# Wide attentions: layer norm, values and attention in one block per layer

**Profile.** How to read it: one execution, slowest core, us unless ns; L and a number is a source line. 1 busy time by engine, 2 the same in 40 slices (tenths; PEclk the granted TensorE clock), 3 DMA queues, 4 the chain that set the end, 5 groups by cost and what they waited for, 6 DMA issues and landing times. The chain is left out here.

```text
span 2428.0 us, 33089 instructions
## 1 busy us (share of the span) xinstructions
PE 1945.9 (80%) x10220; PEld 1263.0 (52%) x10220; DVE 1646.1 (68%) x3044; ACT 1230.0 (51%) x2172; POOL 976.1 (40%) x1594
## 2 busy tenths in 40 slices
PE   6699999994999599984999975599579999974062
PEld 5355555553777334433777762488446555544061
DVE  3477777764999356645999964599467777755132
ACT  3466666653788345543555543255466666632030
POOL 0566666661221323322212100244167777750515
PEclk8799999996999779886999976699789999995596
DMA  3022222122210000002111000244112222220262
GB/s 121 21 32 28 27 30 31 27 25 61 74 63 18 9 1 1 1 1 70 50 58 37 18 1 5 78 143 130 30 14 34 34 34 34 34 23 1 70 198 62
DMA packets 119854, 104.80 MB, mean 43 GB/s; under 512 B 23740, under 2 KB 103287, under 8 KB 119543
## 3 DMA queue, kind: packets, MB, share of 16 engines
q1 hardware_dynamic: 116376, 94.61, 16.9%
q0 software_dynamic: 3328, 8.33, 1.1%
HBM read 74.36 MB, written 11.80 MB: 35 GB/s over the span
## 5 line engine op out<-in xcount | busy, mean ns | idle before, releaser
L756 ACT ACTIVATE probs_t<-p_ps 128x512 f32<-128x512 f32 (+3 forms) x512 | 257.7, 517 | 205.1 <-PE p_ps L655 191.6
L795 DVE TENSOR_REDUCE neg_max<-s_ps 128x1 fp32r<-128x512 f32 (+3 forms) x512 | 296.5, 579 | 75.2 <-PE s_ps L638 46.8
L1670 DVE TENSOR_TENSOR a_low_e<-weighed_e,a_high_e 128x512 fp32r<-128x512 f32 (+1 forms) x324 | 268.9, 830 | 0.3
L666 PE MATMUL o_ps<-probs_t,v 128*64 128x512 f32 (+3 forms) x1024 | 234.4, 537 | 2.4 <-POOL probs_t L559 2.4
L79 PE MATMUL up_ps<-h_high_e,w_high_e 128*128 128x512 f32 (+1 forms) x520 | 210.0, 404 | 19.3 <-DVE h_low_e L1694 19.1
L1611 ACT CAST a_high_e<-weighed_e 128x512 fp32r<-128x512 f32 (+1 forms) x324 | 199.4, 615 | 50.9 <-DVE weighed_e L1665 49.4
L651 PE MATMUL p_ps<-q_parts,k_parts_a 128*128 128x512 f32 (+3 forms) x512 | 218.3, 426 | 3.2 <-ACT probs_t L756 3.2
L1397 POOL TENSOR_TENSOR w_high_e<-w_slot_e,zeros 128x256 fp32r<-128x256 f32 (+3 forms) x49 | 75.0, 1532 | 361.9 <-PE up_ps L81 210.6
L81 PE MATMUL up_ps<-h_high_e,w_low_e 128*128 128x512 f32 (+1 forms) x520 | 206.8, 398 | 0.0
L80 PE MATMUL up_ps<-h_low_e,w_high_e 128*128 128x512 f32 (+1 forms) x520 | 206.5, 397 | 0.0
L635 PE MATMUL s_ps<-k_parts_a,q_parts 128*128 128x512 f32 (+3 forms) x512 | 187.1, 367 | 12.2 <-DVE z_inverse L809 11.6
(11 more groups left out here) (315 smaller groups left out, 4509.5 us busy)
## 6 DMA issues: line engine op xcount, KB each, us to landing
g_slot_e<-g_rows SPq DMA_DIRECT2D x66, 512.0 KB, 4.1
h_feat<-z_inverse SPq DMA_DIRECT2D x512, 32.0 KB, 2.7
slots_in<-zeros SPq DMA_DIRECT2D x8, 512.0 KB, 7.3
wq_slot<-l_wq SPq DMA_DIRECT2D x64, 64.0 KB, 2.3
wk_slot<-l_wk SPq DMA_DIRECT2D x64, 64.0 KB, 1.9
w_slot_e<-l_w SPq DMA_DIRECT2D x16, 256.0 KB, 2.8
se_xb<-slots_in SPq DMA_DIRECT2D x16, 256.0 KB, 3.4
se_w<-l_w SPq DMA_DIRECT2D x16, 256.0 KB, 3.5
```

The source lines that it names most:

```text
L666: mm = pe.matmul(o_ps[half(h), g % 2, seen(c)], core.v[:, batch(g) * Q + c, f:f + DV], pt[:, j % 4, c, seen(c)], start=c == 0, stop=c == Q ...
L756: act.activation(pt[:, j % 4, i, seen(i)], p_ps[:, i % 2, seen(i)], ACT.Exp).then_inc(probs.sem, 1)
L795: dve.tensor_reduce(nm[:, j % 2, i:i + 1], s_ps[:, i % 2, 0:keys(i)], AX_X, ALU.max, negate=True)\
L1670: dve.tensor_tensor(a_lo[:, u % 4, :], a_f[:, u % 4, :], a_hi[:, u % 4, :].bitcast(F32), ALU.subtract)\
```

**Starting point.**

| what | before |
| --- | --- |
| time, median of 3 runs | 2434.79 us (2434.47 to 2434.96) |
| the profiled execution's own time | 2429.67 us |
| its span | 2428.0 us |
| busy in the span: TensorE, VectorE, ScalarE, GpSimd | 80%, 68%, 51%, 40% |
| mean granted TensorE clock | 0.882 |

**Task.**

```python
mod = (silu(c) @ wmod).reshape(B, 6, 1, D)
sa, ca, ga, sb, cb, gb = (mod[:, k] for k in range(6))
ga = (2 * (ga >= 0) - 1) * maximum(abs(ga), 0.25)
h = layernorm(x) * (1 + ca) + sa
q, k, v = h @ Wq, h @ Wk, h @ Wv          # (B, S, 16, 64) each
attn = softmax(q @ k.T / 8)               # per batch and head, causal in layer 3
x = x + ga * ((attn @ v) @ Wo + bo)
```

**Modification.** The wide attention's block now also holds its layer norm and its values. The layer norm becomes a class whose steps a block calls where it wants them; in the wide attention it works in the attention's own buffers (`p_ps`, a slot of `probs_t`, `ctx_t`). The value weights are loaded in the attention block into a slot of `probs_t` and split on GpSimd, between the clearings. The first query projection comes behind the third transposition of the layer norm; all 32 value products follow in a burst over three PSUM banks (those of `o_ps` and `y_ps`), with the first key projection behind the fourth and the second query projection behind the eighth. (`V_FIRST` is the number of products in the burst: all.) The order of products within a batch is by column half, then by tile.

In the setup, five rows of gates are made in place of eight, `zeros` has half the width, and 16 transfers in place of 8 clear the slots in memory. The experts' split adds one column of zeros that is broadcast, in place of a full tile.

```diff
-ZERO_FILLS = L3_SLOTS * P // (P * 1024)
+ZERO_FILLS = L3_SLOTS * P // (P * S)
...
+GATE_ROWS = [(l, 0) for l in range(LAYERS)] + [(LAYERS - 1, 1)]
...
-    core.gate = sb("gate", [P, LAYERS, 2, B, P])
+    core.gate = sb("gate", [P, len(GATE_ROWS), B, P])
...
-    core.zeros = sb("zeros", [P, 1024])
+    core.zeros = sb("zeros", [P, S])
...
-    rows = [(l, k) for l in range(LAYERS) for k in range(2)]
+    rows = GATE_ROWS
...
+class LayerNorm:
+    def __init__(self, core, layer, half, ps, xm, small):
+        self.core, self.layer, self.half, self.ps, self.xm = core, layer, half, ps, xm
+        names = ("stats", "aggr", "var", "std", "rstd", "shift", "normed_dve", "normed_act", "transposed", "h")
+        (self.stats, self.aggr, self.var, self.std, self.rstd, self.shift, self.xn_dve, self.xn_act, self.tr,
+         self.done) = (signal(core, f"ln_{n}") for n in names)
+        self.ends = {f"ln_{n}": B for n in names}
+        self.st = small[:, 0:6 * NT].rearrange("p (t c) -> p t c", c=6)
+        self.mv = small[:, 6 * NT:8 * NT].rearrange("p (t c) -> p t c", c=2)
+        self.ve, self.sd, self.rs, self.nb = (small[:, k * NT:(k + 1) * NT] for k in range(8, 12))
+    def tiles(self, b):
+        return range(Q * b, Q * b + Q)
+    def all_tiles(self, b):
+        return slice(Q * b, Q * b + Q)
+    def statistics(self, dve, b):
+        for t in self.tiles(b):
+            last = dve.bn_stats(self.st[:, t, :], self.core.x[:, t, :])
+        last.then_inc(self.stats.sem, 1)
+    def variance(self, dve, b):
+        dve.wait_ge(*self.stats(b + 1))
+        for t in self.tiles(b):
+            last = dve.bn_aggr(self.mv[:, t, :], self.st[:, t, :])
+        last.then_inc(self.aggr.sem, 1)
+        dve.wait_ge(*self.aggr(b + 1))
+        dve.tensor_scalar(self.ve[:, self.all_tiles(b)], self.mv[:, self.all_tiles(b), 1], 1e-5, None, ALU.add)\
+           .then_inc(self.var.sem, 1)
+    def normalise_first(self, dve, b):
+        own = self.all_tiles(b)
+        dve.wait_ge(*self.std(b + 1))
+        dve.reciprocal(self.rs[:, own], self.sd[:, own]).then_inc(self.rstd.sem, 1)
+        dve.wait_ge(*self.rstd(b + 1))
+        dve.scalar_tensor_tensor(self.nb[:, own], self.mv[:, own, 0], -1.0, self.rs[:, own], ALU.mult, ALU.mult)\
+           .then_inc(self.shift.sem, 1)
+        for t in self.tiles(b)[:Q // 2]:
+            last = dve.tensor_scalar(self.xm[:, t, :], self.core.x[:, t, :], self.mv[:, t, 0:1], self.rs[:, t:t + 1],
+                                     ALU.subtract, ALU.mult)
+        last.then_inc(self.xn_dve.sem, 1)
+    def root(self, act, b):
+        act.wait_ge(*self.var(b + 1))
+        act.activation(self.sd[:, self.all_tiles(b)], self.ve[:, self.all_tiles(b)], ACT.Sqrt)\
+           .then_inc(self.std.sem, 1)
+    def normalise_rest(self, act, b):
+        act.wait_ge(*self.shift(b + 1))
+        for t in self.tiles(b)[Q // 2:]:
+            last = act.activation(self.xm[:, t, :], self.core.x[:, t, :], ACT.Identity, bias=self.nb[:, t:t + 1],
+                                  scale=self.rs[:, t:t + 1])
+        last.then_inc(self.xn_act.sem, 1)
+    def transpose(self, pe, b):
+        pe.wait_ge(*self.xn_dve(b + 1))
+        pe.wait_ge(*self.xn_act(b + 1))
+        if b >= 2:
+            pe.wait_ge(*self.done(b - 1))
+        for q in range(Q):
+            mm = pe.transpose(self.ps[:, b % 2, q * P:(q + 1) * P], self.xm[:, Q * b + q, :], self.core.ident[:])
+        mm.then_inc(self.tr.sem, 1)
+    def modulate(self, act, b):
+        core, layer, half = self.core, self.layer, self.half
+        act.wait_ge(*self.tr(b + 1))
+        act.activation(core.h[:, b * S:(b + 1) * S], self.ps[:, b % 2, :], ACT.Identity,
+                       bias=core.shift[:, layer, half, b:b + 1],
+                       scale=core.scale[:, layer, half, b:b + 1]).then_inc(self.done.sem, 1)
+LN_SMALL = 12 * NT
...
-        tmp = lambda name, shape, dt=F32: ctx.enter_context(nc.sbuf_tensor(f"{name}_{layer}{half}", shape, dt))
-        st = tmp("ln_st", [P, NT, 6])
-        mv = tmp("ln_mv", [P, NT, 2])
-        ve = tmp("ln_ve", [P, NT])
-        sd = tmp("ln_sd", [P, NT])
-        rs = tmp("ln_rs", [P, NT])
-        nb = tmp("ln_nb", [P, NT])
-        xm = tmp("ln_xn", [P, NT, P])
+        tmp = lambda name, shape: ctx.enter_context(nc.sbuf_tensor(f"{name}_{layer}{half}", shape, F32))
         ps = ctx.enter_context(nc.psum_tensor(f"ln_ps_{layer}{half}", [P, 2, S], F32))
-        tiles = lambda b: range(Q * b, Q * b + Q)
-        all_tiles = lambda b: slice(Q * b, Q * b + Q)
-        by_dve, by_act = lambda b: tiles(b)[:Q // 2], lambda b: tiles(b)[Q // 2:]
+        ln = LayerNorm(core, layer, half, ps, tmp("ln_xn", [P, NT, P]), tmp("ln_small", [P, LN_SMALL]))
...
+    V_JOBS = [(Q * b + q, c) for b in range(B) for c in range(2) for q in range(Q)]
+    V_BANKS, V_FIRST = 3, len(V_JOBS)
...
+        ln = LayerNorm(core, layer, 0, p_ps, pt[:, 0].rearrange("p q (r d) -> p (q r) d", d=P), ctx_t)
+        wv_s = pt[:, 2, 0:2, :]
+        wv_hi, wv_lo = tmp("wv_high", [P, 2, S], F32R), tmp("wv_low", [P, 2, S], F32R)
+        tokens = lambda b: slice(b * S, b * S + S)
+        v_bank = lambda n: o_ps[:, n % V_BANKS, :] if n % V_BANKS < 2 else y_ps[:]
+        v_jobs_in = lambda j, i: range(V_FIRST + 8 * j + 2 * i, min(V_FIRST + 8 * j + 2 * i + 2, len(V_JOBS)))
...
-                for g in range(WS):
+                load(0)
+                sp.dma_start(wv_s.rearrange("p c n -> p (c n)"), wv).then_inc(wv_loaded.sem, 16)
+                for g in range(1, WS):
...
+                def split_values(c):
+                    pool.tensor_tensor(wv_hi[:, c, :], wv_s[:, c, :], core.zeros[:, 0:S], ALU.add).then_inc(wv_high.sem, 1)
+                    pool.wait_ge(*wv_high(c + 1))
+                    pool.tensor_tensor(wv_lo[:, c, :], wv_s[:, c, :], wv_hi[:, c, :].bitcast(F32), ALU.subtract)\
+                        .then_inc(wv_split.sem, 1)
+                pool.memset(k_b[:].bitcast(F32), 0.0).then_inc(cleared.sem, 1)
                 split(0)
+                pool.memset(q_b[:].bitcast(F32), 0.0).then_inc(cleared.sem, 1)
+                pool.wait_ge(*wv_loaded(16))
+                split_values(0)
+                split_values(1)
                 split(1)
+                pool.wait_ge(*w_split(2))
+                for h in range(2):
+                    pool.wait_ge(*cleared(2 + h))
+                    pool.memset(k_b[max_rows(h), h::2, :].bitcast(F32), 1.0).then_inc(cleared.sem, 1)
+                pool.wait_ge(*cleared(4))
                 pool.tensor_tensor(ident_r[:], core.ident[:], core.zeros[:, 0:P], ALU.add).then_inc(cleared.sem, 1)
                 pool.memset(to_rows[:], 0.0).then_inc(cleared.sem, 1)
-                pool.wait_ge(*cleared(2))
+                pool.wait_ge(*cleared(6))
                 for h in range(2):
                     pool.memset(to_rows[:, h, h * 16:h * 16 + 16], 1.0).then_inc(cleared.sem, 1)
-                for m in (q_b, k_b):
-                    pool.memset(m[:].bitcast(F32), 0.0).then_inc(cleared.sem, 1)
-                for h in range(2):
-                    pool.wait_ge(*cleared(6 + h))
-                    pool.memset(k_b[max_rows(h), h::2, :].bitcast(F32), 1.0).then_inc(cleared.sem, 1)
...
                     pool.wait_ge(*bo_gated(b + 1))
+                    pool.wait_ge(*ln.xn_dve(b + 1))
+                    pool.wait_ge(*ln.xn_act(b + 1))
...
+                def values(n):
+                    t, c = V_JOBS[n]
+                    if n < 2 * Q and n % Q == 0:
+                        pe.wait_ge(*wv_split(c + 1))
+                    if n % (2 * Q) == 0:
+                        pe.wait_ge(*h_split(t // Q + 1))
+                    if n >= V_BANKS:
+                        m = n - V_BANKS
+                        pe.wait_ge(*(v_by_act if m % 2 else v_by_dve)(m // 2 + 1))
+                    at = slice(t * P, (t + 1) * P)
+                    three_passes(pe, v_bank(n), core.h_hi[:, at], core.h_lo[:, at], wv_hi[:, c, :], wv_lo[:, c, :])\
+                        .then_inc(v_full.sem, 1)
...
                         pe.wait_ge(*w_split(g + 1))
+                        pe.wait_ge(*h_split(batch(g) + 1))
...
+                    if c == 0 and g == 0:
+                        pe.wait_ge(*v_by_act(len(V_JOBS) // 2))
+                        pe.wait_ge(*v_by_dve(len(V_JOBS) // 2))
...
-                project(0, 0, None)
-                project(0, 1, q_made(2))
-                project(1, 0, k_made(2))
+                for b in range(B):
+                    ln.transpose(pe, b)
+                    if b == 2:
+                        project(0, 0, None)
+                for n in range(V_FIRST):
+                    values(n)
+                    if n == 3:
+                        project(0, 1, q_made(2))
+                    if n == 7:
+                        project(1, 0, k_made(2))
+                pe.wait_ge(*cleared(CLEARS))
                 pe.wait_ge(*loaded(32))
...
```

(138 more changed lines are left out.)

81 lines of the change are left out of this document (35 added, 46 removed).

**Effect.** New time over old: 0.9818, so faster.

The changed kernel takes 2389.49 us (median of 4 runs, 2387.84 to 2391.16) against 2434.63 us: 0.9818 of the time before, with a 95% interval of 0.9801 to 0.9835, or 45 us less (40 to 48). The profiled execution itself took 2387.84 us, its span is 2385.9 us and the mean granted clock 0.887; TensorE, VectorE, ScalarE and GpSimd are busy for 81%, 69%, 51% and 41% of it.

What follows compares the result with a forecast made beforehand. No engine was taken to be full ahead of the first head step of layers 0 and 3: each waits for the next. Savings of 22 + 22 + 2.6 + 1, about 48 us, gave 2387 us, range 2375 to 2405.

Steps and rivals of the forecast that it cites:

- the sum of 48 us: Whole kernel: 22 us in layer 0, 22 in layer 3, 2.6 in the setup and 1 of low clock saved.
- Layer norm to first value product: Wide attention's start: value products begin about 12 us after the statistics instead of 16.8, splits delaying by 1.5 us.
- The burst: Value products: stays near 24.9 us, lengthened to some 29.5 by two projections (about 2.6) and one stall (about 2).
- The stall of some 2 us: Inside the burst of value products: one stall at the key split, about 2 us.
- Behind the burst: Last value to first score: 22.1 us before; loads, weight splits and clearing would run under layer norm and burst.
- 12.81 us of waiting for the clearing: Layer 0, kernel before, ahead of the first score: query copies wait 12.81 us for GpSimd's clearing of the key parts.
- the two attentions: Layers 0 and 3: first score about 42 us after the statistics instead of 63.9, saving 22 us in each.
- Setup: Start of the kernel: five gate rows instead of eight, saving about 2.6 us.
- A low clock saved at the head steps: A burst leading straight into the head steps may save a microsecond or so of low clock.

Runs made afterwards that it cites:

- the six traces: Traces of the kernel before, the changed kernel and four follow-ups: experts' split alone, clearing order alone, GpSimd held, last h later; setup 27.06 to 30.17 us.

**Why the prediction came out right, and which of its terms did not.**

The main cause of the 45 us is the one forecast: the 22.12 us between the last value product and the first score of a wide attention, in which the engines waited in turn for weight loads, weight splits, the clearing of two buffers and the projections, are gone, since all this now runs under the layer norm and the value products. In layer 0 the burst of value products grew by 5.96 us and the layer norm ahead of it by 1.55, which leaves 14.6: from the statistics to the first score, layer 0 takes 49.25 us in place of 63.86 and layer 3 49.15 in place of 63.45. The attention stages are 15.4 and 13.4 us shorter. A part of it needs no joined blocks: with only GpSimd's order of clearing changed, in the kernel before, the first score came 6.25 and 6.52 us sooner and the kernel took 0.9956 of its time (0.9939 to 0.9973).

That the sum of 48 us came near the 45 measured is luck. In the traces the attentions, the setup and the experts give 28.8 + 3.0 + 6.2 = 38.0 us: the attentions fall 15 us short of their forecast, and the experts, for which the sum had no term, give 6. Of the other 4.1 us between the two spans, 3.8 lie in the narrow attention and the scan, whose work is untouched, and the last 3 are the difference between these two executions and the medians.

- **Layer norm to first value product: forecast 12 us, measured 18.36** (16.81 before). This step failed, in two parts. It estimated that the splits of h and q would delay the layer norm by 1.5 us, and it took GpSimd's work beside it to be free. The last transposition of the layer norm, right behind which the first product runs, began 9.69 us after the statistics in the kernel before and 17.62 in the changed one. VectorE's four normalising pairs took 2.79, 2.71, 1.56 and 0.86 us in place of 0.60 each: 5.5 us of waiting for GpSimd. When GpSimd was held until VectorE was done, they took 0.81 and then 0.60 us, which shows that cause, and the last transposition began at 14.05: GpSimd accounts for 3.6 us of the delay. The other 4.4 us, in place of 1.5, stay without it; there VectorE stood twice for 1.7 us until ScalarE had made the high half of a batch of h. That these splits are the whole of the 4.4 us is read from the waits; no run took them out. Holding GpSimd was no gain for the kernel: the attention stages took 515.24 and 464.69 us against 514.58 and 464.89, because the weights' split and the clearing, done later, then held the products and their copies.
- **The burst: forecast 29.5 us, measured 30.89** against 24.93. The two projections took 1.28 + 0.69 = 2.0 us (2.6 forecast). The stall of some 2 us was expected behind the key's split; it came ahead of the fourth product, 2.69 us, where the first copies stand behind the last batch of h. Behind it TensorE's granted clock was 0.51 for 6.20 us. With that batch made behind the eighth product, the stall was 0.85 us, the clock 1.00, and the burst 28.47 us.
- **Behind the burst: forecast that nothing stays, measured nothing.** The first score follows the last product at once. The forecast read 12.81 us of waiting for the clearing out of the kernel before; 6.7 of them lay behind the projection that the waiting copies read. The sum did not use this number.
- **So the two attentions gave 15.4 + 13.4 = 28.8 us where 44 were forecast.**
- **Setup: forecast 2.6, measured 2.98 us.** The time from the fifth gate copy to the next block was read off the kernel before. In the six traces the setup took 29.50 to 30.17 us with eight rows of gates and 27.06 to 27.52 with five, so the forecast is right within the scatter.
- **A low clock saved at the head steps, 1 us: not seen.** From the first score on, layer 0 took 0.81 us less and layer 3 0.92 more.
- **A term that the sum lacked: the experts, 6.2 us.** The diff also lets their split add one broadcast column of zeros. With that line alone changed in the kernel before, the experts of layers 0 and 1 took 3.23 and 3.33 us less, as in the changed kernel, and the kernel took 0.9983 of its time (0.9971 to 0.9995). GpSimd's instruction fell from 1532 to 1291 ns on average, and VectorE's `a_low_e`, with which it collides, from 830 to 799. The prediction passed over this line of the diff.

The first of these in part, and the last, have one cause: VectorE waits while GpSimd works. The Trainium skill, page "SBUF — State Buffer", section "Who interferes with whom", states it: VectorE and GpSimd share a pair of ports, a `tensor_scalar` can need it, a VectorE instruction with two inputs in SBUF contends with a GpSimd instruction that reads SBUF, and the second to come waits for the first. The trace agrees that both kinds wait: the normalising `tensor_scalar` took 2.79 us a pair beside a clearing of 2.23 us, and `a_low_e`, a `tensor_tensor` with two inputs, got shorter with GpSimd's instruction. That it is the second to come that waits, the starts in the trace do not bear out for the `tensor_scalar`: one that began at 37.35 ended at 38.77, behind a GpSimd instruction that ran from 37.42 to 38.69. The prediction did not draw on this section.

What stays open: the narrow attention of layer 1 was 3.16 us shorter in the trace after, with its work unchanged. It ranged from 290.6 to 300.0 us over six traces, so no cause is claimed for it. That the other 8 us of each attention's gain come from the joined blocks is the difference of two measurements, not a run.

**What to carry to other kernels.**

When work of an idle engine is moved under a stretch that another engine bounds, ask first whether the two share something: here GpSimd's clearing and splitting, free by its own idle time, stretched VectorE's pairs from 0.60 to as much as 2.79 us, and the same link made a shorter GpSimd instruction worth 6 us in the experts. And a wait that is taken away may uncover the next in line: undoing the collision brought the first product forward by 2.1 us and the first score by 0.7, so follow the chain to the event that sets the end before counting a gain. Work that is moved into a chain of short steps delays it by its waits as well as its own length: the splits of h, put at 1.5 us, went with 4.4. Read every line of a diff as a term of the sum, the housekeeping too.

**What the runs showed of the hardware.**

- VectorE waited for a GpSimd instruction that began after its own. Of the normalising pair that began at 36.06 us in the changed kernel, the first instruction ran to 37.43 beside a GpSimd instruction from 36.08 to 37.34; the second began at 37.35, with no GpSimd instruction running, and ended at 38.77, behind one that ran from 37.42 to 38.69. The Trainium skill, page "SBUF — State Buffer", section "Who interferes with whom", gives the shared ports to whoever issues first; the starts in this trace show the other order, though they do not show when an instruction takes the ports.
- GpSimd adds a broadcast column faster than a full tile: in the experts, 128x512 took 1358 ns in place of 1643, and 128x896 1909 in place of 2402, on average over the groups, shapes kept apart, with this line alone changed in the kernel before, and with VectorE working beside it. The shortest single ones of 128x512 took 1.26 and 1.04 us, so it is not a matter of VectorE's work alone.
- A stall of 2.69 us in the burst was followed by 6.20 us at a granted clock of 0.51, near 1.2 GHz; one of 0.85 us in the same place, with the last batch of h made later, by 7.09 us at 1.00, that is 2.4 GHz.
- The kernel before scattered over 11.6 us in 15 runs (2425.73 to 2437.32 us), more than most single effects here; the time from the statistics to the first score, 63.45 to 63.94 us in four readings of the unchanged start, tells what the whole time hides.
